# Half of the floor under the exponentials moved to GpSimd, and its normalised rows as a sum and a product

**Profile.** One profiled execution on the slowest core, in us unless ns is written; L12 is line 12 of the kernel. 1 busy time (PEld: TensorE's weight loads), 2 busy tenths in 40 slices (PEclk: granted clock), 3 DMA queues, 4 the chain that ended last, 5 costly groups with the idle time before them and its releaser, 6 DMA issues.

```text
span 355.9 us, 10718 instructions
## 1 busy us (share of the span) xinstructions
PE 326.8 (92%) x3992; PEld 243.0 (68%) x3999; DVE 324.7 (91%) x664; ACT 277.9 (78%) x525; POOL 249.9 (70%) x326
## 2 busy tenths in 40 slices
PE   8789999999999899999999999999868999987995
PEld 5678787877888678888888888886724443444552
DVE  2699999999999999999999999999976899999997
ACT  3388877898887898888888879886818999939970
POOL 4956588999889799888999899976433666721341
PEclk9999999999999999999999999999989999999999
DMA  6534011010011111001110000000000000000435
GB/s 178 163 118 143 26 36 46 29 30 28 28 31 47 30 29 30 29 28 37 44 29 28 28 25 15 13 13 2 2 1 2 0 3 0 0 3 0 172 125 177
DMA packets 19758, 15.69 MB, mean 44 GB/s; under 512 B 2426, under 2 KB 19452, under 8 KB 19708
## 3 DMA queue, kind: packets, MB, share of 16 engines
q1 hardware_dynamic: 18704, 14.16, 13.0%
q10 hardware_dynamic: 1004, 0.86, 0.9%
HBM read 10.82 MB, written 4.19 MB: 42 GB/s over the span
## 4 chain that ended last, share of the span: by engine, by line
PE 46%; DVE 22%; ACT 8%; issue 6%; POOL 2%; DMA 1%; DVEq 0%; POOLq 0%; ACTq 0%
PE ps_g L528 6%; PE ps_g L547 5%; PE ps_s L499 5%; PE ps_g L448 5%; PE ps_s L481 5%; DVE mx L1013 4%; PE ps_g L432 3%; ACT Hb L871 3%; PE ps_g L459 3%; PE ps_g L460 2%; PE ps_g L434 2%; PE ps_g L658 2%; DVE pT L1048 2%; DVE y L1409 2%; PE ps_s L664 2%
## 5 line engine op out<-in xcount | busy, mean ns | idle before, releaser
L742 ACT ACTIVATE pT<-ps_g 128x512 f32<-128x512 f32 x126 | 65.1, 603 | 25.5 <-PE ps_g L528 25.2
L1013 DVE TENSOR_REDUCE mx<-ps_s 128x16 f32<-128x2048 f32 x32 | 73.2, 2287 | 1.6 <-PE ps_s L499 1.0
L748 ACT ACTIVATE pT<-pT 128x1024 f32<-128x1024 f32 x63 | 67.4, 1070 | 0.0
L997 POOL TENSOR_TENSOR Hb<-Hb,upc 128x512 f32<-128x512 f32 x23 | 29.0, 1275 | 24.0 <-ACT upc L877 15.3
L961 POOL TENSOR_SCALAR xh<-X,mv,rstd 128x256 f32<-128x256 f32 x31 | 43.9, 1416 | 1.0 <-POOL rstd L952 0.5
L528 PE MATMUL ps_g<-qa,ka 32*128 32x128 f32 x1024 | 37.5, 282 | 5.6 <-issue 3.4
L1048 DVE TENSOR_SCALAR pT<-pT 128x1024 f32<-128x1024 f32 x63 | 41.1, 694 | 0.0
L528 PEld LDWEIGHTS ps_g<-qa,ka 32*128 32x128 f32 x1024 | 32.2, 186 | 12.2 <-issue 12.1
L965 POOL TENSOR_SCALAR Z<-X,mv,rstd 128x256 f32<-128x256 f32 x30 | 39.0, 1301 | 0.5
L499 PE MATMUL ps_s<-km,qT 32*128 32x256 f32 x512 | 34.7, 379 | 2.5 <-ACT xhT L783 1.2
L946 POOL TENSOR_TENSOR attn<-o,rc 128x256 f32<-128x256 f32 x31 | 19.6, 633 | 22.0 <-DVE rc L1103 22.0
(11 more groups left out here) (176 smaller groups left out, 777.4 us busy)
## 6 DMA issues: line engine op xcount, KB each, us to landing
X<-in_x SPq DMA_DIRECT2D x32, 128.0 KB, 2.3
out<-y SPq DMA_DIRECT2D x15, 256.0 KB, 2.4
ctx<-in_ctxT SPq DMA_DIRECT2D x32, 64.0 KB, 1.8
ctx<-in_ctxT SPq DMA_DIRECT2D x32, 32.0 KB, 2.0
wd_f<-in_w_down SPq DMA_DIRECT2D x1, 704.0 KB, 4.2
wg_f<-in_w_gate SPq DMA_DIRECT2D x1, 640.0 KB, 4.5
wu_f<-in_w_up SPq DMA_DIRECT2D x1, 640.0 KB, 4.3
wq<-in_Wq ACTq DMA_DIRECT2D x1, 256.0 KB, 4.5
```

Source lines behind the costliest of these rows:

```text
L742: eng.activation(pT[b.par][:, w, :], STRIPS[w], ACT.Relu, scale=-1.0).then_inc(s["act_neg"], 1)
L748: eng.activation(tiles, tiles, ACT.Exp, scale=-1.0).then_inc(s["act_exp"], 1)
L1013: eng.tensor_reduce(mx[:, :, :], ps_s[:, :, :].rearrange("p w (j t) -> p w j t", j=4), AX.X, ALU.max).then_inc(s["dve_max"], 1)
```

**Old kernel.**

- time, median of 3: 358.26 us
- the profiled execution: 357.76 us, its span 355.9 us
- busy: TensorE / VectorE / ScalarE / GpSimd: 326.8 / 324.7 / 277.9 / 249.9 us
- attention stage, about: 24 to 256 us of the span
- one step: two row maxima begin at: 149.21 and 156.59 us
- granted TensorE clock, mean: 0.995

**Task.**

```python
def layernorm(x): return (x - mean(x)) / sqrt(var(x) + 1e-5)      # over the channels

# attention: 16 heads of 16 channels, 128 queries, 128 keys per sequence
q, k, v = layernorm(x) @ Wq + bq, ctx @ Wk + bk, ctx @ Wv + bv
attn = softmax(clip(q @ k.T / 4, -1e4, 1e4))
x = x + (attn @ v) @ Wo + bo

# feed-forward, 704 hidden; one scale for the whole activation tensor
z = layernorm(x)
xq = clip(round(z / sx), -128, 127) * sx                # sx from max |z| over everything
h = silu(xq @ wq(w_gate).T) * (xq @ wq(w_up).T)
x = x + (clip(round(h / sh), -128, 127) * sh) @ wq(w_down).T   # sh from max |h|
```

**Modification.** The first half of the exponentials is held above the floor by GpSimd, at the beginning of its step, in an instruction of two operations (least with 2.0, then greatest with `FLOOR`; an exponential here is at most 1, so the first leaves all as it is). VectorE keeps the second half. GpSimd's normalisations, before `(x - mean) * rstd`, become `(x + less) * rstd`, with `less` = 0 - mean from an instruction of one value per row. TensorE waits for both clips.

```diff
+            less1 = sba("less1", [P, 1])
+            less2 = sba("less2", [P, 1])
...
                 wait(eng, s["act_v"], m.count())
-                wait(eng, s["dve_clip"], m.count(2, 2))
+                wait(eng, s["pool_clip"], m.count())
+                wait(eng, s["dve_clip"], m.count())
                 weigh_tiles(m, range(4), BANK_A[:, :]).then_inc(s["pe_pv"], 1)
...
         @block.gpsimd
...
+            def clip(b):
+                if b.there():
+                    tiles = pT[b.par][:, 0:2, :]
+                    wait(eng, s["act_exp"], b.count(2, 1))
+                    eng.tensor_scalar(tiles, tiles, 2.0, FLOOR, ALU.min, ALU.max).then_inc(s["pool_clip"], 1)
+
             def step(b):
                 n, m = b + 3, b - 4
+                if b.c < B:
+                    clip(b - 1)
...
+                    if own_n:
+                        wait(eng, s["xh_done"], (n - 1).count())
+                        eng.tensor_tensor(less1[:, :], round_sb[:, 1:2], mv1[n.par][:, 0:1], ALU.subtract) \
+                           .then_inc(s["pool_less1"], 1)
...
+                    if own_m:
+                        wait(eng, s["z_done"], (m - 1).count())
+                        eng.tensor_tensor(less2[:, :], round_sb[:, 1:2], mv2[m.par][:, 0:1], ALU.subtract) \
+                           .then_inc(s["pool_less2"], 1)
...
-                    eng.tensor_scalar(xh[n.par][:, :], X[:, n.c, :], mv1[n.par][:, 0:1], rstd1[:, 0:1],
-                                      ALU.subtract, ALU.mult).then_inc(s["xh_done"], 1)
+                    wait(eng, s["pool_less1"], n.count(1, 0))
+                    eng.tensor_scalar(xh[n.par][:, :], X[:, n.c, :], less1[:, 0:1], rstd1[:, 0:1],
+                                      ALU.add, ALU.mult).then_inc(s["xh_done"], 1)
...
-                    eng.tensor_scalar(Z[:, m.c, :], X[:, m.c, :], mv2[m.par][:, 0:1], rstd2[:, 0:1],
-                                      ALU.subtract, ALU.mult).then_inc(s["z_done"], 1)
+                    wait(eng, s["pool_less2"], m.count())
+                    eng.tensor_scalar(Z[:, m.c, :], X[:, m.c, :], less2[:, 0:1], rstd2[:, 0:1],
+                                      ALU.add, ALU.mult).then_inc(s["z_done"], 1)
...
         @block.vector
...
             def clips(b):
-                for half in range(2):
-                    clip(b, half)
+                clip(b, 1)
```

More of the change, by code:

```diff
@@ L135, in xattn_ffn @@
         small = sb("small", [P, 16])
-        round_sb = sb("round_sb", [P, 1])
+        round_sb = sb("round_sb", [P, 2])
         eps_sb = sb("eps_sb", [P, 1])
@@ L161, in xattn_ffn @@
             "dve_hq dve_y dve_xr dve_xqT dve_res "
-            "act_exp act_neg act_km act_xt act_v act_q act_misc act_w16 act_wT act_xr act_silu act_silu5 "
+            "pool_clip act_exp act_neg act_km act_xt act_v act_q act_misc act_w16 act_wT act_xr act_silu act_silu5 "
             "act_up act_h1 act_xqT "
-            "pool_init pool_eps1 pool_rs1 pool_ka xh_done pool_bo pool_attn pool_eps2 pool_rs2 z_done "
+            "pool_init pool_less1 pool_less2 pool_eps1 pool_rs1 pool_ka xh_done pool_bo pool_attn pool_eps2 pool_rs2 z_done "
             "pool_h pool_y "
@@ L322, in spread_max @@
                .then_inc(s["pe_small"], 1)
-        NINIT = 8
+        NINIT = 9
         NCONST = 6
@@ L601, in last_batches @@
                 shifted_scores(b)
-                eng.wait_ge(s["dve_clip"], prev.count(2, 2))
+                eng.wait_ge(s["pool_clip"], prev.count())
+                eng.wait_ge(s["dve_clip"], prev.count())
                 weigh_tiles(prev, range(4), BANK_M).then_inc(s["pe_pv"], 1)
@@ L608, in last_batches @@
                 turn_weights(3)
-                eng.wait_ge(s["dve_clip"], b.count(2, 1))
+                eng.wait_ge(s["dve_clip"], b.count())
                 weigh_tiles(b, (0, 1), BANK_A[:, :]).then_inc(s["pe_pv"], 1)
@@ L915, in _ @@
             fills = [(ones[:, :], 1.0), (vaug[0][:, :, :], 1.0), (eps_sb[:, :], EPS), (minus_half[:, :], -0.5),
-                     (vaug[1][:, :, :], 1.0), (round_sb[:, :], ROUND), (HMAX[:, :, :], 0.0),
+                     (vaug[1][:, :, :], 1.0), (round_sb[:, 0:1], ROUND), (round_sb[:, 1:2], 0.0), (HMAX[:, :, :], 0.0),
                      (shifts[:, :], 0.0)]
```

**After the run.** Change in run time: -1.4%.

The kernel after takes 352.93 us (median of 4 runs, 352.08 to 353.25) against 357.92 us before (median of the 4 runs beside them): ratio 0.9861, 95% interval 0.9836 to 0.9886, so 1.4% faster. The profiled execution took 352.74 us, its span 350.8 us against 355.9.

A forecast was written before the change was run, and what follows sets the result against it. TensorE, the fullest engine at 29.53 of 30 us in the attention stage, was taken as the bound, with VectorE close under it; 3 us from its waits and 0.7 us in the last batch took 358.3 to 354.6 us, range 350.5 to 360.

The forecast's parts named there:

- 3 in the steps: Attention steps: a VectorE 0.7 us ahead in each step takes away most of TensorE's listed waits, put at 3 us.
- 0.7 in the last batches: Last batch of attention: the clips lie on the chain of waits with no TensorE work beside them, giving 0.7 us.
- GpSimd as full as before: GpSimd in the attention steps: with the clip and additions it stays at about 6.6 us a step.
- VectorE's 21 us: Attention stage, 31 steps: one of two clips leaves VectorE, 694 ns a step, returning only as far as TensorE waits.
- TensorE's waits of 2.6 us (no visible cause) and 2.5 us (for the shifts): Whole attention stage: TensorE's waits before its shifted scores, 2.6 us, and for shifts following the row maxima, 2.5 us.
- The sum-and-product form: GpSimd's two normalisations in each attention step: about 0.5 us each instead of 1416 and 1301 ns, 1.7 us a step less.
- the clip 1.2 to 1.5: GpSimd's clip of 1024 values in each attention step, with one input: expected to take 1.2 to 1.5 us.
- The strongest way to slower: Attention steps: new normalisations no quicker, clip 2.1 us, GpSimd 9.1 us a step, about 414 us; slower overall given 0.22.

**Why the prediction was nearly right, and which terms were mis-sized.**

The prediction said 354.6 us (350.5 to 360), a gain of 3.7 us: 3 in the steps, 0.7 in the last batches, GpSimd as full as before. Measured: 352.93 us, 5.0 less than before. The main cause of the gain is the half of the clips, 0.69 us a step, that leaves VectorE: with that half simply left out, and GpSimd untouched, the kernel took 353.29 us, ratio 0.988, the same as the whole change with 0.986. The quicker normalisations alone made it slower, 359.49 us against 358.06. They are needed in the main to make room: with the clip moved and the old normalisations it took 355.11 us.

"TensorE is the fullest engine, so VectorE's 21 us come back only as far as TensorE waits": right for the plain steps. With the first clip of two left out they are 7.13 us wherever the shifts are not held up, and with both left out 7.13 us still, with nothing but TensorE's matmuls in the chain of waits from 188 to 200 us. 21 us off VectorE brought 4.5 us in the steps.

"That takes away most of TensorE's waits of 2.6 us (no visible cause) and 2.5 us (for the shifts): 3 us": the direction was right, the term was mis-sized, and what it was read from was the wrong list. The first wait fell to 0.8 us, the second only to 2.1, 2.2 us together, while the steps gained 3.4 us, and 4.5 us in the kernel without the first clip. That 3 lies so near 3.4 is in part luck: the relief was worth more than forecast, and GpSimd's new work took some of it back. The step that failed was to take the listed waits of the matmuls as all that can be got back. TensorE's weight loads wait too. In the same stretch those of the shifted scores stood idle for 10.1 us before, those of the shifts for 6.0 us; after, 6.9 and 3.3 us; with no clips at all 6.5 and 1.2. Not all of that is time lost, since matmuls run beside the loads.

The wait "for no visible cause" has a cause: VectorE's shifted queries `qa`. In 27 of the 32 steps before, the first weight load of the shifted scores begins 0.07 us behind the end of VectorE's last instruction on `qa`, and after an idle time of up to 1 us; with no clips at all it does so in only 6. A step before, VectorE's two instructions and then the load:

```profile
189.75 0.79 DVE L1038 SCALAR_TENSOR_TENSOR qa<-qT,own_rows,ps_s 128x256 f32<-128x256 f32 x2
```

```profile
190.61 0.57 PEld L528 LDWEIGHTS ps_g<-qa,ka 32*128 32x128 f32 x16 [0.26 <-issue]
```

A measure that needs no list is the distance of two steps: before, the 30 distances between the row maxima of sequences 1 and 31 sum to 225.2 us, where 30 plain steps of 7.13 us are 213.9, so 11.3 us stood above the floor. That is a bound and not a forecast: the change brought the sum to 221.5 us, and with no clips at all it is still 218.5. Of the 11.3 us, 7.4 lay in the 13 steps in which VectorE also works on the weights, and there VectorE, not TensorE, can be the chain of waits: four steps in a row, from 87.6 to 118.9 us, hold 31.4 us for 28.5 us of TensorE's steps. Yet the change got back only 0.2 us in those 13 steps and 3.5 us in the other 17.

"The last batches give another 0.7 us, for a clip on the chain": the size came, 21.94 to 21.22 us, but only in part for this reason, which is luck. With the clip left out alone the last batches take 21.75 us, 0.2 less; with the quicker normalisations alone 21.64, 0.3 less. After the last exponentials the chain went through one of GpSimd's normalisations of `Z`, 1.22 us in the old form; in the kernel after it no longer does.

"The sum-and-product form takes about 0.5 us, the clip 1.2 to 1.5, GpSimd stays as full as now": right for the last, 26.95 us of 30 both before and after, and nearly for the first, 0.65 and 0.55 us; the clip is cheaper, 1.04 us. The strongest way to slower, a clip of 2.1 us and a kernel of 414 us, did not come, but its neighbour lay close: the same clip written with one operation takes 2.77 us, fills GpSimd (30.00 of 30) and makes the kernel 376.7 us.

What the prediction had left out: GpSimd's work beside VectorE costs VectorE something. While GpSimd's clip runs, VectorE's instruction that makes the shifts stands still, 503 ns in the median against 192, and it lies just ahead of TensorE's transposes of the shifts. A plain step of the kernel after takes 7.17 us against 7.13, and its steps sum to 1.1 us more than with the clip left out and GpSimd untouched. How much of the 1.1 us is the held-up shifts was not isolated, since the normalisations differ as well. GpSimd's sum `ka` does the same: with the clip left out it held up the shifts in three plain steps in a row, and these took 7.23 to 7.32 us where others took 7.13. The Trainium skill, in "SBUF — State Buffer", section "SBUF: two separate sides", says that GpSimd and certain VectorE instructions take one pair of ports in turn, and that the later blocks. With that the trace of the kernel after agrees: the shifts begin 0.56 us behind GpSimd's clip and end within 0.04 us of it.

And 0.8 us were gained before the first mark, the row maxima of sequence 1, which nobody had asked for. All four kernels that have the changed GpSimd start (one fill more, a wider constant) reach it at 18.4 to 18.5 us, the three that don't at 19.0 to 19.3. Why is open: it is one profile of each, and the runs of the kernel before alone differ by more, 356.6 to 358.9 us.

**What to carry to other kernels.**

Where two engines are both near full, don't take the listed waits of one engine's matmuls for all that a relief of the other can bring. Look at the waits of its weight loads, and at the distance of whole steps from its bare work, which bounds the gain: here 11.3 us, of which half of the clips brought 3.7 on GpSimd and 4.8 left out, and all of them left out 6.7. On GpSimd the form of an instruction can weigh more than its data: time it before giving it work, and try other ways to write the same operation (here least and greatest for greatest alone, plus and times for minus and times). Work moved to GpSimd also lands on VectorE's instructions beside it: look at the durations of the small ones, for they may be the ones that another engine waits for.

**What the runs showed of the hardware.**

On GpSimd, in float32 and with one tensor read: minus and times on 256 values 1.21 us at the least and 1.22 to 1.42 us in the mean of a kernel, plus and times 0.55 us at the least and 0.55 to 0.71 in the mean; least and greatest on 1024 values 1.04 us, greatest alone 2.77 us. For the clip, fewer operations were slower. Whether it is the subtraction or the pair that was slow in the normalisations is open. The Trainium skill, in "GPSIMD Engine Reference", section "Elementwise — side-by-side cycle accounting", gives 1.03 cycles for each element where a body has at most two operations; at the 1.2 GHz that it uses in the same paragraph this makes an estimate of 0.88 us for 1024 values and 0.22 us for 256. The two-operation clip, at 1.04 us, lies 0.16 us above that estimate and agrees if this is the start of the instruction, which no run here shows. The one-operation clip, at 2.77 us, does not, nor do the normalisations of minus and times, at 1.21 us and above.

VectorE's instructions of one input were held up by GpSimd, even small ones: the shifts of 16 values took up to 0.98 us in the kernel after, a conversion 1.44 us for 0.55 with only the normalisations changed. The Trainium skill, in the section of "SBUF — State Buffer" named above, says that the pair is held for the whole instruction. The trace of the kernel with the one-operation clip does not fit that: GpSimd's clip is recorded from 154.12 us for 2.76 us, and VectorE's shifts begin inside it and end long before it, at 155.19. In the 27 steps of that kernel in which the clip held up the shifts they end 1.06 to 1.07 us behind its start, which is where they end with the two-operation clip of 1.04 us as well. Nor does GpSimd's normalisation of minus and times hold up everything: in the kernel before, it is recorded from 86.58 us for 1.35 us, and VectorE's conversion from 87.13 us ends inside it after its usual 0.55 us. Spans on GpSimd are rough, so this is a doubt and not a proof. The two lines of the one-operation clip, from that kernel's timeline:

```profile
154.12 2.76 POOL L938 TENSOR_SCALAR pT<-pT 128x1024 f32<-128x1024 f32 x1
```

```profile
154.27 0.92 DVE L1049 TENSOR_SCALAR shifts<-mx 128x16 f32<-128x16 f32 x1
```
